# Third layer of a graph kernel: mask and maximum fused per graph, maximum as the exponent's bias

### What is the reference?

```python
h = jnp.einsum('bnc,cf->bnf', x, W)
s1 = jnp.einsum('bnf,f->bn', h, a1)
s2 = jnp.einsum('bnf,f->bn', h, a2)
e = jax.nn.leaky_relu(s1[:, :, None] + s2[:, None, :], negative_slope=ALPHA)
e = e * mask[None, :, :]
att = jax.nn.softmax(e, axis=2)
h_prime = jnp.einsum('bij,bjf->bif', att, h)
return jax.nn.elu(h_prime + beta * h)
```

### What was edited?

Mask and row maximum become one fused VectorE instruction per graph (four per group). GpSimd negates the four maxima, and the exponent runs per graph with the negated maximum as bias and the row sum as its accumulator output. VectorE's sum is gone, and GpSimd's subtraction with it. In addition TensorE turns p2 before it spreads s2, and VectorE runs `p2t_part` before `elu_neg`.

```diff
--- before.py
+++ after.py
@@ -36,6 +36,7 @@
     ALPHA = 0.2
     BIG = 1000000000.0
     TINY = 1e-30
+    LEAST = -3e38
     assert N == P and GN == 512 and C == 2 and R == 4
 
     ctx = ExitStack()
@@ -128,6 +129,8 @@
         p2 = sb("p2", [P, GB, N])
         p2_t = sb("p2_t", [P, GB, N])
         mx2 = sb("mx2", [P, GB])
+        nmx2 = sb("nmx2", [P, GB])
+        minus = sb("minus", [P, GB])
         sum2 = sb("sum2", [P, GB])
         ri2 = sb("ri2", [P, GB])
 
@@ -462,10 +465,10 @@
 
             def l2(g, slot):
 
-                spread_s2(g - 1)
                 has_p = not (isinstance(g, int) and g == 1)
                 if has_p:
                     turn_p2(g - 2)
+                spread_s2(g - 1)
                 turn(g + 2 * G, 5)
                 pe.wait_ge(S("h_ready"), g)
                 if has_p:
@@ -721,10 +724,12 @@
 
                 dve.wait_ge(S("e_ready"), g + 1)
                 dve.scalar_tensor_tensor(e2[:], e2[:], ALPHA, e2[:], ALU.mult, ALU.max).then_inc(S("lr_ready"), 1)
+                dve.wait_ge(w_in, 16 * len(loads))
                 dve.wait_ge(S("lr_ready"), g + 1)
-                dve.tensor_tensor(e2[:], e2[:], bc(adj_n[:], GB), ALU.mult).then_inc(S("masked2"), 1)
-                dve.wait_ge(S("masked2"), g + 1)
-                dve.tensor_reduce(mx2[:], e2[:], AX_X, ALU.max).then_inc(S("max2_ready"), 1)
+                for b in range(GB):
+                    i = dve.tensor_tensor_reduce(e2[:, b, :], e2[:, b, :], adj_n[:], 1.0, LEAST, ALU.mult, ALU.max,
+                                                 mx2[:, b:b + 1])
+                i.then_inc(S("max2_ready"), 1)
 
             def lo2(g):
 
@@ -732,11 +737,9 @@
                 dve.scalar_tensor_tensor(flat(h_lo[:]), flat(ps[:, 5:7, :]), 0.0, f32(flat(h_hi[:])), ALU.max,
                                          ALU.subtract).then_inc(lo_ready, 1)
 
-            def sum_probs2(g):
+            def invert_sums2(g):
 
                 dve.wait_ge(S("exp2_ready"), g + 1)
-                dve.tensor_reduce(sum2[:], p2[:], AX_X, ALU.add).then_inc(S("sum2_own"), 1)
-                dve.wait_ge(S("sum2_own"), g + 1)
                 dve.reciprocal(ri2[:], sum2[:]).then_inc(S("ri2_ready"), 1)
 
             def p2t_part(g):
@@ -764,11 +767,11 @@
                 has_x = not (isinstance(g, int) and g == 1)
                 if has_x:
                     elu_pos(g - 2)
-                sum_probs2(g - 1)
+                invert_sums2(g - 1)
                 stats(*stats_args)
+                p2t_part(g - 1)
                 if has_x:
                     elu_neg(g - 2)
-                p2t_part(g - 1)
                 mask_max2(g)
                 if not (isinstance(g, int) and g == G - 1):
                     lo2(g + 1)
@@ -799,7 +802,7 @@
                 lo3(g + 1, slot)
 
             elu_pos(G - 2)
-            sum_probs2(G - 1)
+            invert_sums2(G - 1)
             lo3(0, 0)
             elu_neg(G - 2)
             stats(3 * G + 2, 2, S("fin2"), 3)
@@ -956,8 +959,6 @@
             def sum_rows(g):
 
                 act.wait_ge(S("s2_done"), g + 1)
-                if not (isinstance(g, int) and g == 0):
-                    act.wait_ge(S("shifted2"), g)
                 for b in range(GB):
                     i = act.activation(e2[:, b, :], ps[:, 4, b * N:(b + 1) * N], ACT.Identity, bias=s12[:, b, 0:1])
                 i.then_inc(S("e_ready"), 1)
@@ -977,8 +978,13 @@
 
             def exp_probs2(g):
 
-                act.wait_ge(S("shifted2"), g + 1)
-                act.activation(p2[:], p2[:], ACT.Exp).then_inc(S("exp2_ready"), 1)
+                act.wait_ge(S("nmax2_ready"), g + 1)
+                if not (isinstance(g, int) and g == 0):
+                    act.wait_ge(S("p2_turned"), g)
+                for b in range(GB):
+                    i = act.activation(p2[:, b, :], e2[:, b, :], ACT.Exp, bias=nmx2[:, b:b + 1],
+                                       accum_out=sum2[:, b:b + 1])
+                i.then_inc(S("exp2_ready"), 1)
 
             def l2(g, slot, last=False):
 
@@ -1064,6 +1070,7 @@
             pool.memset(expo[:], -0.5)
             pool.memset(eps_c[:], EPS)
             pool.memset(ones[:], 1.0)
+            pool.memset(minus[:], -1.0)
             pool.memset(ident[:], 0.0).then_inc(S("su_zero"), 1)
             pool.wait_ge(S("su_zero"), 1)
             pool.affine_select(out=ident[:], in_=ident[:], compare_op=ALU.not_equal, fill=1.0, base=0,
@@ -1128,21 +1135,19 @@
                 pool.wait_ge(S("ri2_ready"), g + 1)
                 pool.tensor_tensor(p2[:], p2[:], bcol(ri2[:], N), ALU.mult).then_inc(S("p2_ready"), 1)
 
-            def shift2(g):
+            def negate_max2(g):
                 pool.wait_ge(S("max2_ready"), g + 1)
-                if not (isinstance(g, int) and g == 0):
-                    pool.wait_ge(S("p2_turned"), g)
-                pool.tensor_tensor(p2[:], e2[:], bcol(mx2[:], N), ALU.subtract).then_inc(S("shifted2"), 1)
+                pool.tensor_tensor(nmx2[:], mx2[:], minus[:], ALU.mult).then_inc(S("nmax2_ready"), 1)
 
             rstd_part(2 * G + 2, xn_ready, 2 * G + 2)
-            shift2(0)
+            negate_max2(0)
             scale2(0)
             with pool.Fori(1, G - 1) as g:
                 rstd_part(g + 2 * G + 2, xn_ready, g + 2 * G + 2)
-                shift2(g)
+                negate_max2(g)
                 scale2(g)
             rstd_part(3 * G + 1, None, 0, 1)
-            shift2(G - 1)
+            negate_max2(G - 1)
             scale2(G - 1)
             rstd_part(3 * G + 2, S("hn_ready"), 1, 0)
 
```

### What did one profiled run look like?

How to read it: one execution, slowest core, us unless ns; L and a number is a source line. 1 busy time by engine, 2 the same in 40 slices (tenths; PEclk the granted TensorE clock), 3 DMA queues, 4 the chain that set the end, 5 groups by cost and what they waited for, 6 DMA issues and landing times.

```text
span 827.8 us, 18850 instructions
## 1 busy us (share of the span) xinstructions
PE 739.7 (89%) x6545; PEld 637.1 (77%) x6545; DVE 654.3 (79%) x1293; ACT 530.8 (64%) x870; POOL 542.6 (66%) x496
## 2 busy tenths in 40 slices
PE   5999999999699999999999999999687778877997
PEld 4888888888577777778777777877576667666997
DVE  4666667767878889888888888888589999977884
ACT  2655544555476776767767776777577777755662
POOL 1632323232499999999999999999545555546983
PEclk9999999999999999999999999999999999999999
DMA  6441000000000000000000000000000000001333
GB/s 221 150 132 45 0 0 0 0 0 0 1 2 0 0 0 1 0 0 0 0 0 0 0 0 0 0 0 0 0 1 0 0 0 0 0 1 51 116 113 127
DMA packets 20913, 19.94 MB, mean 24 GB/s; under 512 B 1696, under 2 KB 20768, under 8 KB 20896
## 3 DMA queue, kind: packets, MB, share of 16 engines
q1 hardware_dynamic: 20896, 19.73, 7.3%
HBM read 11.34 MB, written 8.39 MB: 24 GB/s over the span
## 4 chain that ended last, share of the span: by engine, by line
POOL 34%; issue 28%; PE 15%; DVE 15%; ACT 5%; POOLq 1%; DMA 1%; DVEq 0%; SPq 0%; ACTq 0%
POOL pr L1106 11%; PE ps L241 7%; POOL pr L1099 7%; POOL rstd L1051 4%; POOL h_lo L1058 4%; POOL xs L1062 4%; DVE sums L675 2%; PE ps L510 2%; ACT pr L889 2%; DVE st L554 2%; DVE xs L753 2%; DVE h_lo L732 2%; PE ps L334 1%; PE ps L459 1%; DVE xs L759 1%
## 5 line engine op out<-in xcount | busy, mean ns | idle before, releaser
L1099 POOL TENSOR_TENSOR pr<-wstage,mx 128x1024 f32<-128x1024 f32 x64 | 121.5, 1898 | 22.8 <-DVE mx L670 20.3
L1106 POOL TENSOR_TENSOR pr<-pr,rinv 128x1024 f32<-128x1024 f32 x64 | 120.7, 1897 | 15.5 <-DVE rinv L680 15.5
L665 DVE TENSOR_TENSOR wstage<-ps,maskb 128x1024 f32<-128x1024 f32 x64 | 77.5, 1211 | 36.2 <-PE ps L350 36.2
L836 ACT ACTIVATE xn<-xs,nmr,rstd 128x256 f32 (+1 forms) x192 | 99.4, 592 | 7.5 <-POOL nmr L1054 7.5
L884 ACT ACTIVATE pr_t<-ps 128x512 f32<-128x512 f32 x128 | 72.7, 593 | 46.1 <-PE ps L363 46.1
L675 DVE TENSOR_REDUCE sums<-pr 128x8 f32<-128x1024 f32 x64 | 78.0, 1219 | 20.8 <-ACT pr L889 20.8
L554 DVE BATCH_NORM_STATS2 st<-xs 128x6 f32 (+1 forms) x256 | 89.4, 411 | 5.1 <-DMA xs<-in_x_dram 4.2
L889 ACT ACTIVATE pr<-pr 128x1024 f32<-128x1024 f32 x64 | 67.9, 1062 | 39.1 <-POOL pr L1099 39.0
L1046 POOL TENSOR_TENSOR veps<-mv,eps_c 128x4 f32<-128x4 f32 x64 | 25.5, 399 | 97.1 <-DVE mv L561 97.1
L363 PE MATMUL ps<-ident,pr 128*128 128x128 f32 x512 | 79.3, 289 | 8.3 <-POOL pr L1106 6.9
L670 DVE TENSOR_REDUCE mx<-wstage 128x8 f32<-128x1024 f32 x64 | 78.1, 1220 | 2.2
(11 more groups left out here) (154 smaller groups left out, 2071.1 us busy)
## 6 DMA issues: line engine op xcount, KB each, us to landing
xs<-in_x_dram SPq DMA_DIRECT2D x16, 512.0 KB, 3.6
out_dram<-xs SPq DMA_DIRECT2D x15, 512.0 KB, 3.0
out_dram<-xs SPq DMA_DIRECT2D x2, 256.0 KB, 2.2
wq<-in_L_gnn_Wq_dram SPq DMA_DIRECT2D x1, 256.0 KB, 3.6
wk<-in_L_gnn_Wk_dram SPq DMA_DIRECT2D x1, 256.0 KB, 4.3
wv<-in_L_gnn_Wv_dram SPq DMA_DIRECT2D x1, 256.0 KB, 4.0
w_o<-in_L_gnn_Wo_dram SPq DMA_DIRECT2D x1, 256.0 KB, 5.5
wstage<-in_L_gnn_Wq_dram SPq DMA_DIRECT2D x1, 256.0 KB, 5.7
```

The lines of the kernel that those rows point to most:

```text
L665: dve.tensor_tensor(sc[:, b2], ps[:, 0:R, b2 * C * N:(b2 + 1) * C * N].rearrange("p r (f n) -> p r f n", f=C), maskb[:].unsqueeze(1).unsqu ...
L836: i = act.activation(xn[:, b, :], xg(g, b, 1), ACT.Identity, bias=nmr[:, 0, b:b + 1], scale=rstd[:, 0, b:b + 1])
L1099: pool.tensor_tensor(pr[:, half, b2].rearrange("p r f n -> p (r f) n"), sc[:, b2].rearrange("p r f n -> p (r f) n"), bcol(mx[:, b2, :], N) ...
L1106: pool.tensor_tensor(t, t, bcol(rinv[:, b2, :], N), ALU.mult).then_inc(S("prob_ready"), 1)
```

### How fast was the old version?

| | us |
|---|---|
| median of 3 runs (828.24 to 829.95) | 828.34 |
| profiled execution, own time | 829.58 |
| profiled execution, span of the trace | 827.8 |
| TensorE busy (matmul) | 739.7 |
| VectorE busy | 654.3 |
| GpSimd busy | 542.6 |
| ScalarE busy | 530.8 |

### What was predicted before the run?

Two limits together bound the third layer: the loop from h_lo to h_lo (8.81 us) and VectorE (busy 8.72 of 8.90 us). Saving 0.2 to 0.4 us in some 15 passes, 3 to 6 us, gave 824.3 us, range 819.5 to 828.7.

### Faster or slower?

Run time stayed within half a per cent, down by 0.43%.

The changed kernel takes 825.06 us (median of 5 runs, 824.43 to 825.58) against 828.34 us: a ratio of 0.9957 (95% interval 0.9944 to 0.997), 3.3 us less. Its profiled span is 823.8 us against 827.8. VectorE's busy time fell from 654.3 to 637.6 us and GpSimd's from 542.6 to 522.9, ScalarE's rose from 530.8 to 544.1. So VectorE gave up 16.7 us and the kernel got 3 to 4 of them. The third layer starts earlier than the 625 us given with the profile before: in the kernel before its first h_lo stands at 597.89 us.

A forecast was written before the change was run, and what follows sets the result against it.

The forecast's parts named there:

- the loop would gain less than VectorE: Third layer: VectorE alone loses about 15 us of work, the loop between engines gains only 3 to 6 us in all.
- the sum outside the loop: VectorE's sum, 674 ns a group, lies outside the third layer's loop; only mask and maximum, 1.38 us, lie in it.
- The price of four fused instructions: On VectorE, four fused instructions over 128 elements take 0.9 to 1.2 us a group, a read of the accumulator included.
- the 0.33 that the prediction reckoned with: In the loop on VectorE, mask and maximum, 1.38 us, become about 1.05 us of fused instructions.
- The gain of 0.2 to 0.4 us a pass: Each of some 15 third-layer passes gets 0.2 to 0.4 us shorter, 3 to 6 us in all.
- e and the reordered turn of p2 would become the limit together: Third layer: e's arrival and TensorE's reordered turn of p2 take over as limit, holding the gain to 3 to 6 us.
- the new order would let e start no later: On TensorE the turn of p2, now ahead of the spread of s2, fits the wait for s12; e starts no later.
- the predicted time of 824.3 us: Whole kernel: 824.3 us, range 819.5 to 828.7; faster by over 0.2% with chance 0.68, within 0.2% 0.20.
- The way to end slower that the prediction named: Fused instructions of 0.4 us or more: four take 1.6 us, not 1.38; 0.3 us a pass gives 833 us; slower 0.12.

### Why was the prediction right, and what its sum left out?

The main cause of the gain: a loop between the engines sets the pace of the third layer, from h_lo on VectorE through TensorE's projection and ScalarE's e back to VectorE, and the four fused instructions shorten the one piece of it that VectorE owns. From the leaky maximum to h_lo it takes 1.68 us in place of 2.05; the rest of the loop stayed at 6.73 against 6.76 (in the shorter of the two kinds of pass that alternate; the third layer has 13 passes from the second h_lo to the fifteenth, and they took 112.97 us in place of 115.90). With the fused instructions alone (and the wait that comes with them), nothing else changed, the kernel took 823.18 us, so this part earns all of the gain. That the loop sets the pace is shown by extra work: three spare fused instructions between the leaky maximum and h_lo made a short pass at full clock 0.63 us longer (9.04 against 8.41), and the same three at another place in VectorE's queue made it no longer.

- That the loop would gain less than VectorE was right. In the 13 passes VectorE's work fell by (112.56 - 98.14) / 13 = 1.1 us a pass, and a short pass by 0.40. The prediction put the sum outside the loop, and the runs agree: the exponent part without the fused instruction (sum and subtraction gone, in the old order of work) took 827.51 us, a ratio of 0.9988 with an interval from 0.9972 to 1.0003. In the full change VectorE waits where it did not before: 10.9 us in 12 passes, for the turned p2. Three spare fused instructions put into that wait left the 13 passes at 113.01 against 112.97 us.
- The price of four fused instructions, estimated at 0.9 to 1.2 us, was a little high: from 668.66 they start every 0.21 us and h_lo follows at 669.51, 0.85 us later. An instruction takes 287 ns and the read of its accumulator 82 ns, and they overlap. Mask and maximum had taken 1.33 us, so this saves 0.48; but the first fused instruction starts 0.83 us after the leaky maximum, where the mask started 0.72 after it, and 0.37 is left. That this lies so close to the 0.33 that the prediction reckoned with (1.38 less about 1.05) is partly luck. Whether the 0.11 us comes from the instruction or from the wait added ahead of it was not separated.
- The gain of 0.2 to 0.4 us a pass was right: 0.40 in a short pass, some 0.28 in a long one (9.09 and 8.81 us), and (115.90 - 112.97) / 13 = 0.23 on average with the slow pass told of below.
- That e and the reordered turn of p2 would become the limit together is half shown. In a short pass the leaky maximum starts at 667.83, e ends at 667.78, and the elu step that stands behind the turned p2 ends at 667.92, so both are there. But with both old orders put back a short pass takes 8.37 to 8.40 us against 8.41, and there e is the last (it ends at 648.00 and the leaky maximum starts at 648.03 in one of them), so e alone sets the same pace.
- That the new order would let e start no later was right: in a short pass e ends 6.68 us after h_lo, before 6.67. In a long pass the leaky maximum starts 7.12 to 7.17 us after h_lo in place of 7.01 to 7.06; with the old orders it is 7.11 to 7.14, so this comes with the exponent part and not with the order.
- The prediction looked at e alone, and there its sum lacked a term. With the new orders TensorE's idle time stands in one longer piece ahead of the projection: 1.69 to 2.08 us against 1.21 to 1.52. In one of the 13 passes the granted clock then fell to 0.83 and the pass took 9.90 us, about 1.5 more than its kind. With both old orders put back in the full change, the 13 passes took 111.33 us at a clock of 1.00 in place of 112.97. In these profiled executions the two orders thus took back some 1.6 us, a loss that the predicted time of 824.3 us does not hold; the times of the whole kernel, 825.06 and 824.06 us with overlapping intervals, do not resolve it. With the old orders the gain is (115.90 - 111.33) / 13 = 0.35 us a pass; that the mean with the slow pass, 0.23, lies near the middle of the forecast is partly luck.
- The way to end slower that the prediction named, fused instructions of 0.4 us, did not come (they start 0.21 us apart). The real danger was the clock: without the fused instruction, but with the exponent part and the new orders, the kernel took 845.5 us, 11 of its 13 passes taking over 10 us and the granted clock at 0.86 on average, and with the old orders 827.51. Three spare fused instructions ahead of h_lo in the full change, 0.63 us a pass, cost 20 us in the same way.

TensorE's granted clock has two levels here: the pairs of projection matmuls take 0.40 us at full clock (2.4 GHz) and 0.63 in the stretches where the granted clock is down (1.2 GHz). The Trainium skill, page "TensorE: Matmul & The Clock Gate", section "HAM oscillation — how this bites in real kernels", says that idle gaps between bursts of matmuls can throttle TensorE again in each turn of a loop. This trace agrees in part: at 845.5 us the clock falls again in 11 of the 13 passes. But in that section the burst after a gap starts slow; here eight of the 11 start their projection fast and slow down within it (0.40 us at 619.37, 0.63 at 620.00), and three start slow (0.67 us at 670.75).

What stays open: what in the two orders brings the clock down. That they do is shown, by putting them back; that it is the length of the wait is not, and the length alone does not decide. In the full change the pass of 9.90 us had waited 2.08 us, and four others that waited 2.07 or 2.08 kept the full clock; with the spare work ahead of h_lo two passes began their projection after 2.71 us of waiting and kept it. The two orders were put back together only, so the share of each is not known either.

### What carries over to other kernels?

Find the loop between the engines before pricing a change, and count only what the change takes out of that loop: 0.37 us of fused instructions earned all of it, while 0.67 us of sum, off the loop, became a wait. When TensorE lies in the loop and is not full, look at its granted clock pass by pass after any new order of work: here two orders that cost nothing at full clock (8.41 us a short pass against 8.39 with the old ones) took 1.5 us in each pass in which the clock fell, one of 13 in the full change and 11 of 13 without the fused instructions. Where a change has several parts, time each alone: here the smallest edit was as good as the whole.

### What did the runs show that was not expected?

- Three spare fused instructions, 0.63 us a pass, ahead of h_lo cost 20 us in all, against 13 times 0.63 = 8.2: nine of the 13 passes had a granted clock of 0.84, and the mean over them all was 0.88 in place of 0.98.
- ScalarE's per-graph exponents with accumulated sums cost ScalarE more (about 1.0 us a pass) than the sum had cost VectorE (0.67 us): 394 ns each, and 191 ns for the read of the accumulator, starting every 0.39 us. Four take about 1.66 us (669.90 to 671.56) where one exponent over the group took 0.63.
- A tiny GpSimd operation got faster where nothing of it was changed. The sum of variance and epsilon (128x4) took 1087 ns on average in the third layer before, when VectorE's elu step over two SBUF tiles ran beside it, and 200 ns after, when VectorE was waiting instead. The product that follows it (nmr) rose from 453 to 804 ns, since it now meets that elu step. The sum, before and after:

```profile
L1046 POOL TENSOR_TENSOR veps<-mv,eps_c 128x4 f32<-128x4 f32 x12 | 13.0, 1087 | 10.5 <-DVE mv L561 10.5
...
L1052 POOL TENSOR_TENSOR veps<-mv,eps_c 128x4 f32<-128x4 f32 x13 | 2.6, 200 | 11.9 <-DVE mv L564 11.9
```

The Trainium skill, page "SBUF — State Buffer", section "Who interferes with whom", says that a VectorE instruction with two SBUF inputs contends with a GpSimd instruction that reads SBUF. The trace agrees with it: with both old orders put back in the full change the elu step runs beside the sum, and the sum takes 1.09 us again (at 645.67). No run here separated this contention from anything else that the elu step does.
